# The order of the last stage of a mixture-of-experts block: next unit's input inside the running unit, expert weights by their own steps, row numbers as integers

### What does this kernel compute?

```python
x = x + _L0_ffn_ref(_layernorm(x), ...)     # its last step: h = tanh(x @ wo.T + c_final @ uo.T + bo)
x = x + _L1_attn_ref(_layernorm(x), ...)    # linear attention by chunks of 64, 8 heads, o * rsqrt(mean(o*o)) * rms_w, then @ Wo.T
x = x + _L1_ffn_ref(_layernorm(x), ...)     # experts:
def _L1_ffn_ref(x, Wg, W1, b1, W2, b2):     # E = 8 experts, D = 128, F = 512
    S = sigmoid(xt @ Wg); G, I = top_k(S, 2)
    h = gelu(einsum('nd,edf->enf', xt, W1) + b1[:, None, :])
    y = einsum('enf,efd->end', h, W2) + b2[:, None, :]
    out = einsum('ne,end->nd', combine, y)  # combine holds the two gates of each row
```

### Which lines change?

Five edits, all in the last stage:

- `h` and `hT` of the next unit stand inside the running unit, ahead of its last output jobs, and `ln2` of a unit comes before `rms` of the unit before it.
- `rms`, `ln3` and `top2` are each split into two jobs, with other jobs between the parts.
- `fetch_up` and `fetch_down` (the copies of a tile's W1, b1 and W2, b2) are jobs of their own, those of tiles 0 and 1 inside the last unit; in the run of tiles they stand right before the tile.
- A unit's four `rows` jobs stand together; `list` 1 moves into the last unit.
- The home row is written as an integer, kept by one VectorE copy into a ring of eight (`keep_home`), and three GpSimd operations per tile (`find_homes`) go. Padding rows carry a number out of bounds, which the indirect DMA leaves out.

```diff
+NOWHERE = 1 << 20
+HOMES = 2 * XG
...
+    put(0, "h.0", "h.1", "hT.0", "hT.1")
     for n in range(len(UNITS)):
         o, last = n - 1, n == len(UNITS) - 1
-        put(n, "h.0", "h.1")
-        put(o, "rms")
-        put(n, "hT.0", "hT.1")
-        put(o, "onT.0", "onT.1")
-        put(n, "ln2")
+        put(n, "ln2", "x2T.0", "x2T.1", *per_half(0, *FRONT1[1:]))
+        put(o, "rms", "rms2", "onT.0", "onT.1")
+        put(n, "S.0", "A00.0", "A01.0")
+        put(n, *per_half(1, *FRONT1[1:]))
         put(o, "wo1.0", "wo1.1")
-        put(n, "x2T.0", "x2T.1", *per_half(0, *FRONT1[1:]))
-        put(o, "ln3")
+        put(n, "A10.0", "A11.0")
+        put(o, "ln3", "ln3n")
         if last:
             order.append(("list", 0, None))
-        put(n, "S.0", "A00.0", "A01.0")
-        put(n, *per_half(1, *FRONT1[1:]))
+            fetch(0)
+        put(n, "O0.0", "O1.0", "S.1", "A00.1", "A01.1")
         put(o, "x3T.0", "x3T.1", "gate")
-        put(n, "A10.0", "A11.0", "O0.0", "O1.0", "S.1")
-        put(o, "top2")
+        put(n, "on0.0", "on1.0")
+        put(o, "top2", "top2n")
         if last:
+            fetch(1)
             tile(0)
-        put(n, "A00.1", "A01.1", "on0.0", "on1.0")
+        put(n, "A10.1", "A11.1")
+        put(n + 1, "h.0", "h.1")
         put(o, "pos")
+        if o >= 0:
+            rows(o, 0, 1, 2, 3)
         if last:
-            rows(o, 0, 1)
-            tile(1)
-        put(n, "A10.1", "A11.1", "O0.1", "O1.1", "on0.1", "on1.1")
-        if 0 <= o and not last:
-            rows(o, 0, 1, 2, 3)
-    rows(o, 2)
+            order.append(("list", 1, None))
+        put(n, "O0.1")
+        put(n + 1, "hT.0", "hT.1")
+        put(n, "O1.1", "on0.1", "on1.1")
+    tile(1)
+    order.append(("fetch_up", 2, None))
+    put(n, "rms")
+    order.append(("fetch_down", 2, None))
     tile(2)
-    rows(o, 3)
-    put(n, "rms")
+    order.append(("fetch_up", 3, None))
+    put(n, "rms2")
+    order.append(("fetch_down", 3, None))
     tile(3)
     put(n, "onT.0", "onT.1")
-    order.append(("list", 1, None))
+    fetch(4)
     tile(4)
     put(n, "wo1.0", "wo1.1", "ln3")
+    fetch(5)
     tile(5)
+    put(n, "ln3n")
+    fetch(6)
+    tile(6)
     put(n, "x3T.0", "x3T.1")
...
     put(n, "top2")
     tile(8)
+    put(n, "top2n")
+    fetch(9)
     put(n, "pos")
-    rows(n, 0, 1)
+    rows(n, 0, 1, 2, 3)
     tile(9)
-    rows(n, 2)
     order.append(("list", 2, None))
-    tile(10)
-    rows(n, 3)
-    tile(*range(11, NTL))
+    for i in range(10, NTL):
+        fetch(i)
+        tile(i)
...
-                            sp.wait_ge(homes, 3 * (i - XG) + 2)
+                            sp.wait_ge(homes, i - XG + 1)
...
-                    pool.tensor_scalar(unused[:, s], home, float(2 * NT * P), float(i * MT), ALU.is_ge, ALU.mult).then_inc(homes, 1)
-                    pool.wait_ge(homes, 3 * i + 1)
-                    pool.tensor_tensor(unused[:, s], home, unused[:, s], ALU.add).then_inc(homes, 1)
-                    pool.wait_ge(homes, 3 * i + 2)
-                    pool.tensor_copy(home_int[:, s], unused[:, s]).then_inc(homes, 1)
...
                 def place_results(i):
                     s = i % XG
-                    pool.wait_ge(homes, 3 * i + 3)
+                    pool.wait_ge(homes, i + 1)
                     wait_free(pool, f"dn.{i}")
                     for t in range(MT // P):
-                        pool.indirect_dma_start(yrows[:], bass.IndirectOffsetOnAxis(ap=home_int[:, s, t:t + 1], axis=0),
-                                                ysb[:, s, t], None).then_inc(y_placed[s], 16)
+                        pool.indirect_dma_start(yrows[:], bass.IndirectOffsetOnAxis(ap=home_int[:, i % HOMES, t:t + 1], axis=0),
+                                                ysb[:, s, t], None, bounds_check=2 * NT * P - 1, oob_is_err=False).then_inc(y_placed[s], 16)
...
+                def keep_home(i):
+                    product(f"xT.{i}")
+                    if i >= HOMES:
+                        v.wait_ge(y_placed[i % XG], 32 * ((i - HOMES) // XG + 1))
+                    v.tensor_copy(home_int[:, i % HOMES], xg[:, i % XG, :, D:D + 1].rearrange("p t o -> p (t o)").bitcast(I32)).then_inc(homes, 1)
```

More of the change, by code:

```diff
@@ L144, in rows, with fetch @@
         order.extend(("rows", u, quarter) for quarter in quarters)
+    def fetch(*numbers):
+        for i in numbers:
+            order.extend((("fetch_up", i, None), ("fetch_down", i, None)))
+    put(0, "h.0", "h.1", "hT.0", "hT.1")
     for n in range(len(UNITS)):
         o, last = n - 1, n == len(UNITS) - 1
-        put(n, "h.0", "h.1")
-        put(o, "rms")
-        put(n, "hT.0", "hT.1")
-        put(o, "onT.0", "onT.1")
-        put(n, "ln2")
+        put(n, "ln2", "x2T.0", "x2T.1", *per_half(0, *FRONT1[1:]))
+        put(o, "rms", "rms2", "onT.0", "onT.1")
+        put(n, "S.0", "A00.0", "A01.0")
+        put(n, *per_half(1, *FRONT1[1:]))
@@ L180, in unit_order @@
     tile(4)
     put(n, "wo1.0", "wo1.1", "ln3")
+    fetch(5)
     tile(5)
+    put(n, "ln3n")
+    fetch(6)
+    tile(6)
     put(n, "x3T.0", "x3T.1")
-    tile(6)
+    fetch(7)
+    tile(7)
     put(n, "gate")
-    tile(7)
+    fetch(8)
     put(n, "top2")
     tile(8)
+    put(n, "top2n")
+    fetch(9)
     put(n, "pos")
-    rows(n, 0, 1)
+    rows(n, 0, 1, 2, 3)
     tile(9)
-    rows(n, 2)
     order.append(("list", 2, None))
-    tile(10)
-    rows(n, 3)
-    tile(*range(11, NTL))
+    for i in range(10, NTL):
+        fetch(i)
+        tile(i)
@@ L197, in unit_order @@
     return order
 ORDER = unit_order()
+ALONE = ("list", "rows", "fetch_up", "fetch_down", "ln2", "ln3", "ln3n", "rms", "rms2", "top2", "top2n")
 class Banks:
@@ L275, in build @@
         xrows = nc.dram_tensor("xrows", (XROWS, ROW), F32, kind="Internal").ap()
-        yrows = nc.dram_tensor("yrows", (2 * NT * P + NTL * MT, D), F32, kind="Internal").ap()
+        yrows = nc.dram_tensor("yrows", (2 * NT * P, D), F32, kind="Internal").ap()
         XX = sb("XX", [P, 2 * NT, D])
@@ L350, in build @@
                 late += down * (not flush)
-            elif job in ("list", "rows"):
+            elif job in ALONE:
                 continue
@@ L356, in build @@
                 late += [(f"{job}.{u}.{a}.{j}", k) for j, k in enumerate(next(pair))]
-            elif job not in ("ln2", "ln3", "rms", "top2"):
+            else:
                 late.append((f"{job}.{u}.{a}", next(turns)))
@@ L567, in _ @@
                 pool.wait_ge(pad_ready, 1)
-                pool.iota(pad[:, :, D:D + 1].rearrange("p t o -> p (t o)"), [[1, MT // P]], base=2 * NT * P, channel_multiplier=MT // P,
-                          allow_small_or_imprecise_dtypes=True).then_inc(pad_ready, 1)
+                pool.iota(pad[:, :, D:D + 1].rearrange("p t o -> p (t o)").bitcast(I32), [[0, MT // P]], base=NOWHERE, channel_multiplier=0).then_inc(pad_ready, 1)
                 def stage(b, hp, i, phase):
@@ L1245, in build @@
             xgT = pb("xgT", [D, 2, MT])
-            unused = pb("unused", [P, XG, MT // P])
-            home_int = pb("home_int", [P, XG, MT // P], I32)
+            home_int = pb("home_int", [P, HOMES, MT // P], I32)
             ysb = pb("ysb", [P, XG, MT // P, D])
@@ L1312, in mark_rows @@
                         pool.wait_ge(late_zeros, 9)
-                    pool.iota(xrow[:, :, :, :, D:D + 1].rearrange("p k a t o -> p k a (t o)"), [[NT * P, 2], [N, 2], [1, HT]],
-                              base=b0 * N + hf * HT, channel_multiplier=TB, allow_small_or_imprecise_dtypes=True).then_inc(row_marks, 1)
+                    pool.iota(xrow[:, :, :, :, D:D + 1].rearrange("p k a t o -> p k a (t o)").bitcast(I32), [[NT * P, 2], [N, 2], [1, HT]],
+                              base=b0 * N + hf * HT, channel_multiplier=TB).then_inc(row_marks, 1)
                     pool.wait_ge(xn3_ready, u + 1)
@@ L1355, in _ @@
                             place_results(u - 2)
-                        find_homes(u)
                 place_results(NTL - 2)
@@ L1389, in statistics, with scales @@
                     s.did(v.tensor_tensor(w[:, 0], w[:, 3], w[:, 4], ALU.add))
+                def scales(w):
                     rsqrt(v, s, w[:, 5], w[:, 0], w[:, 1], w[:, 2])
@@ L1439, in output, with fetch_up @@
                                     b2s[:, i % 2].unsqueeze(1).to_broadcast([P, MT // P, D]), ALU.add).then_inc(free[k], 1)
-                def fetch_weights(i):
+                expert = {}
+                def keep_home(i):
[3 more added lines that the diff above has]
+                    v.tensor_copy(home_int[:, i % HOMES], xg[:, i % XG, :, D:D + 1].rearrange("p t o -> p (t o)").bitcast(I32)).then_inc(homes, 1)
+                def fetch_up(i):
                     if i == 0:
                         v.wait_ge(we_loaded, 64)
-                    e = v.value_load(todo[0:1, 1, i:i + 1], min_val=0, max_val=E - 1)
+                    expert[i] = v.value_load(todo[0:1, 1, i:i + 1], min_val=0, max_val=E - 1)
```

(32 more changed lines are left out.)

### Where does the old version spend its time?

The page is one execution under the profiler, slowest core; times in us unless marked ns, Lnnn a source line. Parts: engine busy times, 40 slices in busy tenths (PEclk is TensorE's granted clock), DMA queues, the critical chain, the costliest instruction groups (busy, mean ns, idle before and its releaser), DMA issues. The chain is left out here.

```text
span 1156.9 us, 19761 instructions
## 1 busy us (share of the span) xinstructions
PE 961.1 (83%) x6558; PEld 508.7 (44%) x6558; DVE 509.5 (44%) x1737; ACT 681.1 (59%) x923; POOL 199.0 (17%) x307
## 2 busy tenths in 40 slices
PE   3289999999999999999999859796978686789970
PEld 2123232333333333333323427574766575689860
DVE  5705243462543534622030452737466455424325
ACT  1078989888888888888888414342524234345530
POOL 2000000000000000000000020005041173777770
PEclk9579999999999999999999889998979798989995
DMA  5300402313023023137000040001001021122216
GB/s 147 138 27 26 158 12 90 104 57 121 18 82 111 0 95 98 54 115 220 1 29 1 1 161 4 1 1 39 1 29 29 10 62 33 53 72 68 70 53 222
DMA packets 55723, 75.61 MB, mean 65 GB/s; under 512 B 6264, under 2 KB 41848, under 8 KB 55384
## 3 DMA queue, kind: packets, MB, share of 16 engines
q1 hardware_dynamic: 50144, 63.23, 17.1%
q0 software_dynamic: 4544, 9.45, 2.3%
q10 hardware_dynamic: 960, 1.97, 0.5%
HBM read 30.97 MB, written 43.58 MB: 64 GB/s over the span
## 5 line engine op out<-in xcount | busy, mean ns | idle before, releaser
L925 ACT ACTIVATE prob<-ps 128x1024 f32<-128x1024 f32 x512 | 494.1, 1023 | 124.9 <-PE ps L1069 119.7
L1083 PE MATMUL ps<-prob,V_st 128*32 128x512 f32 x2048 | 280.1, 620 | 0.1
L1069 PE MATMUL ps<-Q_st,K_st 32*128 32x512 f32 x1024 | 204.4, 506 | 37.4 <-ACT prob L925 22.5
L1069 PEld LDWEIGHTS ps<-Q_st,K_st 32*128 32x128 f32 x1024 | 78.9, 185 | 189.6 <-ACT prob L925 149.7
L580 POOL COPY V_st<-VG 128x256 f32<-128x256 f32 (+1 forms) x16 | 6.7, 421 | 569.5 <-PE ps L1083 552.4
L1693 PE MATMUL ps<-xgT,w1s 128*128 128x256 f32 x312 | 83.8, 417 | 25.0 <-issue 23.0
L1347 POOL DMA_INDIRECT yrows<-ysb,home_int x78 | 81.0, 1039 | 47.6 <-DVE ysb L1438 17.9
L1585 ACT ACTIVATE XX<-ps,b1s 128x256 f32<-128x256 f32 x156 | 63.4, 470 | 42.5 <-PE ps L1693 38.8
L1327 POOL DMA_INDIRECT xrows<-xrow,idx x64 | 63.7, 996 | 111.9 <-DVE idx L1543 94.3
L1678 PEld LDWEIGHTS ps<-w2s,XX 128*128 128x128 f32 x624 | 77.7, 196 | 2.5
L1693 PEld LDWEIGHTS ps<-xgT,w1s 128*128 128x128 f32 x312 | 61.9, 209 | 35.0 <-issue 25.0
(11 more groups left out here) (298 smaller groups left out, 1200.9 us busy)
## 6 DMA issues: line engine op xcount, KB each, us to landing
xrows<-pad SPq DMA_DIRECT2D x8, 2376.0 KB, 9.5
qk_rows<-split SPq DMA_DIRECT2D x14, 512.0 KB, 3.4
Q_st<-qk_rows SPq DMA_DIRECT2D x64, 96.0 KB
K_st<-qk_rows SPq DMA_DIRECT2D x60, 96.0 KB
xg<-xrows SPq DMA_DIRECT2D x39, 132.0 KB, 2.2
w<-in_w SPq DMA_DIRECT2D x2, 2048.0 KB, 9.8
qk_rows<-split SPq DMA_DIRECT2D x14, 256.0 KB, 3.4
QK<-yrows SPq DMA_DIRECT2D x4, 512.0 KB, 4.9
```

Of the source, the lines that this page charges most:

```text
L925: act.activation(prob[:, n % PROBS], S[:, n % 2], ACT.Exp).then_inc(probs_ready, 1)
L1069: mm = pe.matmul(S[:, n % 2, j], K_st[rows, i, kt * P:(kt + 1) * P], Q_st[rows, i, qh * HN:(qh + 1) * HN], start=True, stop=True)
L1083: mm = pe.matmul(O[VW * j:VW * (j + 1), qh], V_st[:, i, kt, j], prob[:, (2 * slot + j // 2) % PROBS, j % 2], start=(kt == 0), stop=(kt == ...
```

### What were the times without the change?

| | us |
|---|---|
| median of three runs | 1161.47 (1161.29 to 1162.0) |
| profiled execution, its own time | 1158.79 |
| profiled execution, span | 1156.9 |
| PE busy in the span | 961.1 |
| VectorE (DVE) busy | 509.5 |
| ScalarE (ACT) busy | 681.1 |
| GpSimd (POOL) busy | 199.0 |

### What was predicted before the run?

Bounds: serial VectorE chains in the units, PE waiting for weights and rows in the mixed part, PE itself in the tiles alone. Gains 22 + 3 + 10 + 8 + 2 = 45 us gave 1116 us, range 1096 to 1139.

### What happened to the run time?

New time over old: 0.9599, so faster.

| kernel | median us | ratio to the kernel before, 95% interval | last stage in its trace, us |
|---|---|---|---|
| before | 1161.38 | | 461.8 |
| with the change | 1113.77 | 0.9599 [0.9556, 0.9641] | 417.5 |

The change saves 4.0%, 47.6 us by the medians. The last column is counted from the front transposes of unit 0 (695.13 us before, 694.41 after) to the end of the span. Over all the traces of this study that start lies between 685.8 and 698.5 us, in code that no kernel here changes, so this column compares the changed stage more sharply than the medians do. It rests on one trace of each kernel. The five traces whose units have the same order reach the front transposes of unit 3 at 155.4 us of the stage four times and at 156.2 once, which tells how far two such traces can differ.

What follows compares the result with a forecast made beforehand.

Steps and rivals of the forecast that it cites:

- The unit boundaries: At three unit boundaries, head norm, h addition and layernorm leave PE's path: about 7.5 us each, 22 us in all.
- the gate chain split off: In the last stage, splitting the serial gate chain was given 3 us of gain.
- Earlier weights and split chains: In the mixed part, they return about 10 of 13 us that PE waits at the first matmul of a tile.
- Rows placed sooner and GpSimd's lighter load: In the mixed part, around tile 10, these give about 8 us more.
- The tiles alone: GpSimd loses three small operations, but PE has only 0.4 us idle in 40, so 2 us of gain.
- The strongest way to slower: Bounds-checked indirect DMA costs GpSimd 1 us more a call, 55 us over 39 tiles, giving 1171 us; slower had chance 0.07.
- The first account of the row numbers: Expected of float row numbers put back in the changed kernel: 8 to 11 us more from pace, backlog and later GpSimd end.

### Why was the prediction right in its sum, and where its terms were off?

The prediction was 1116 us (1096 to 1139), from 45 us of gain; the measured time is 1113.77 us, and the last stage got 44.3 us shorter between the two traces. The main cause of the outcome is that serial work of VectorE and of GpSimd left the path on which PE waited, in three parts. Taken one at a time, the next unit's h and layernorm ahead of the head norm are worth 17.9 us of the stage, weights copied ahead with split chains and an earlier list of tiles 10.8 us, and integer row numbers 13.2 us on the kernel before or 18.8 us within the new order. They overlap a little and are not a sum.

- **The unit boundaries were given 22 us (the head norm and the layernorm leave the path between two units), the gate chain split off 3 us.** The last unit's front transposes came 22.1 us sooner, against 25. Undoing the boundaries alone put them back by 17.1 us, so a boundary is worth 5.7 us, not 7.5; the other 5.0 us are from the rest of the new order within a unit, which was not taken apart. The mechanism was right: from the end of a unit's last transposes to the next front it took 14.2 us before and 4.0 after. The idle time right ahead of the layernorm's result hardly changed (4.69 to 3.97 us there); what left this path is the head norm and the work of PE around it. What the term left out is that h's matmuls, which PE did during the head norm before (3.6 us, 795.75 to 799.35, at a granted clock of 1.00), now stand in the running unit's own PE work. They take 3.7 us in the first unit, at a granted clock of 1.00, and 5.8 in each of the next two, at 0.63 (778.49 to 784.33 in the second).
- **Earlier weights and split chains were given 10 us.** With both undone, and the second list back at its place, the stage was 10.8 us longer, and PE's waits at a tile's first matmul were 24.4 us in sum instead of 11.7. In the change itself the stretch from the last unit's front to tile 8 got 13.5 us shorter.
- **Rows placed sooner and GpSimd's lighter load were given 8 us around tile 10.** This term failed in the net: from tile 8 to tile 17 the change gained 0.8 us. PE's waits for rows, 8.1 us before, went as forecast. But a wait that no term had took their place, 7.1 us ahead of tile 14: VectorE stood 9.9 us waiting for a result buffer that GpSimd had still to empty, and copied that tile's weights behind that. Writing the rows together was not what gained: with the last unit's row writes split again the stage took the same 417.5 us, and the wait moved to tile 16. Integer row numbers alone, on the kernel before, gained 9.6 us up to tile 14, as PE no longer waited for rows whose buffer GpSimd's small operations had to free (up to 5.0 us a time); 4.3 us of that were lost again by tile 17, with a wait of 5.3 us for a result buffer.
- **The tiles alone were given 2 us, as PE was held to be their limit.** This step failed in its reason. PE was busy 39.58 of 40 us before, yet the pace then went from about 3.85 to 3.73 us a tile, and from tile 17 to the last matmul the gain was 3.2 us. The Trainium skill says so in "Perfetto Trace Analysis", Identifying the Most-Contended Engine: busy time of matmuls is a poor measure of the distance to the limit, and the share of weight loads is a better one. The traces agree, with 36.51 of 40 us of weight loads before and 37.94 after. Before, GpSimd's calls waited for no result in this stretch: their 22.9 us of idle time were ended by its own conversion of row numbers (13.8) or by nothing the profile shows (9.0). After, they wait 1.5 us a tile for results. This points to GpSimd as the engine that held the tiles back, but no run shows why its round was longer than PE's: either part of the change alone, the new order with float row numbers or integer ones in the old order, was enough for 3.73 us. Counted from tile 14 the gain to the last matmul was only 0.7 us (98.65 to 98.0), since the wait of 7.1 us left PE with slow matmuls: tile 14's first eight took 3.75 us at a granted clock of 0.50, where a tile's eight take 1.73 in the chain at 1.00.
- **The drain behind the last matmul was in no term.** From the end of the last matmul to the load of the results it went from 10.74 to 6.01 us, 4.7 us, as GpSimd had no backlog left. With integer numbers alone on the kernel before it is the same 6.01.
- **The strongest way to slower did not come.** The indirect DMA with a bounds check took 0.98 us of GpSimd a call, against 1.06 in the mean without. The forecast of 1171 us for it was also too high: as an estimate, two calls of 1.06 us with 0.30 us behind each and 2 us more are 4.7 us a tile, 1.0 us over a pace of 3.73, where 1.4 was used; over 39 tiles that is 39 us and not 55.

So the close sum is in part luck. The units fell short by 2.9 us and the stretch around tile 10 by 7.2; the stretch up to tile 8 gave 3.5 us more than its term, the tiles alone 1.2, and the drain, which had no term, 4.6.

The first account of the row numbers fell in the runs. It gave 8 to 11 us to their return, by pace and drain; with float numbers put back in the new order 18.8 came, the drain was 3.2 of them, and pace was no part. With float numbers a row buffer is freed by an operation in GpSimd's queue. That operation came only behind a block of sixteen row writes, which took 20.4 us, and PE waited 13.9 and 8.4 us for loads. With the row writes split as well the waits were 8.7 us in sum, and the stage 10.8 us shorter.

### What carries over to other kernels?

An operation that frees a buffer belongs on an engine whose queue holds nothing long ahead of it: three small operations of about 0.2 us each cost 18.8 us behind a block of DMA calls, and 8.0 us with the block split, some 3 us of each behind the last matmul. When work is moved from a wait into another stretch, price it there too: here it was 3.7 to 5.8 us of matmuls for each unit. Price the drain behind the last matmul by itself, since an engine with a backlog can end later than the one that seems to bound the stage: here GpSimd's last call began 8.0 us after PE's last matmul before, and 3.4 us after.

### What did the runs show of the hardware?

GpSimd's call of an indirect DMA was longer when it started inside a copy of VectorE. From the timeline of the kernel before:

```profile
1050.65 0.43 DVE L1447 COPY w1s<-w 128x512 f32 x1 [0.68 <-issue]
...
1050.80 1.23 POOL L1347 DMA_INDIRECT yrows<-ysb,home_int  x1 [0.51 <-POOL home_int L1340]
...
1052.34 0.96 POOL L1347 DMA_INDIRECT yrows<-ysb,home_int  x1 [0.30 <-issue]
...
1054.51 0.43 DVE L1447 COPY w1s<-w 128x512 f32 x1 [0.69 <-issue]
1054.65 1.23 POOL L1347 DMA_INDIRECT yrows<-ysb,home_int  x1 [0.51 <-POOL home_int L1340]
```

The call took 1.23 us there, and 1.07 at the same place with the float numbers put back in the new order, where the copy began 0.5 us after the call (1015.73 and 1016.25 us). GpSimd's round of one tile was 3.85 us in the first case (1050.80 to 1054.65) and 3.68 in the second (1015.73 to 1019.41). The next round of the second took 3.86 (1019.41 to 1023.27) though its calls took 1.07 and 0.96, so the call's length alone does not set the round. The pattern holds over the kernel before from 1020 to 1120 us: eight calls that began 0.14 to 0.16 us into the copy took 1.22 to 1.24 us, five that began 0.22 to 0.25 us into it took 1.13 to 1.16, and five that began 0.27 to 0.30 us into it took 1.08 to 1.11. The Trainium skill, in "SBUF — State Buffer", Who interferes with whom, says that a copy of VectorE can hold a port pair shared with GpSimd, and that the one that issues second blocks until the first is done. The rows agree with that in direction, with 0.16 us longer where 0.28 us of the copy were left. Whether this made the pace of 3.85 us a tile in the kernel before was not tried by a run of its own.

PE's granted clock did not go in step with PE's busy share. In the kernel before, the stretch from 840 to 880 us, with 30.63 us of PE work in 40, had a mean granted clock of 0.79, and the one from 920 to 960 us, with 27.52, had 0.93. After the change, behind the idle 7.1 us ahead of tile 14, the clock was 0.50 (1.2 GHz) from 982.27 to 986.10 us. The stretch of tiles alone from 1040 us on had 1.00 (2.4 GHz) in both kernels.
